# GpSimd's row addition in two halves, the passage into attention reordered, the last unit's normalisation shared

## The edit

- GpSimd's addition of the base rows to the normalised rows, two instructions, is put on both sides of the clamp; for the last unit it waits for the count instead of the slots' rows.
- In the passage, VectorE normalises the first half before it adds the second half's feed-forward, and takes the exponents of unit 1 behind the second half's normalisation; ScalarE's copies follow that order. TensorE's eight idle turns are split into three and five. In the first attention unit the relations are split around a feed-forward, attention of half 0 goes ahead of the next feed-forward, and that of half 1 ahead of turning unit 1.
- For the last unit, ScalarE takes the statistics of the first two tiles, VectorE those of the last two; VectorE normalises columns 0 to 127 first and the others after the slots' rows.
- The parcels are sent by quarters, and VectorE makes its one-hot array behind the parcels, in two parts. Eighteen idle turns become nine.

```diff
+            def add_rows_half(k, b):
+
+                pool.wait_ge(ln_rows[3], k + 1)
+                ins = pool.tensor_tensor(half(x_all, k, b), half(x_all, k, b), half(xn_all, k, b), ALU.add)
+                if b == UB - 1:
+                    ins.then_inc(base_ready, 1)
+
             def add_rows(k):
-
-                pool.wait_ge(ln_rows[3], k + 1)
                 for b in range(UB):
-                    ins = pool.tensor_tensor(half(x_all, k, b), half(x_all, k, b), half(xn_all, k, b), ALU.add)
-                ins.then_inc(base_ready, 1)
+                    add_rows_half(k, b)
...
                 if after(k, 2):
-                    add_rows(k - 2)
+                    add_rows_half(k - 2, 0)
                 if more:
                     at_least_normal(k + AHEAD)
+                if after(k, 2):
+                    add_rows_half(k - 2, 1)
                 if final == UNITS - 1:
...
             pool.memset(f_rows, 0.0).then_inc(zeroed, 1)
-            pool.wait_ge(rows_known, 1)
+            pool.wait_ge(total_int, 1)
             add_rows(UNITS - 1)
...
             scale_half(0, half_step, 8, half_step)
+            root_half(3, 1, ln_moments[1], UNITS, ln_std[1])
+            scale_half(1, ln_shift[1], UNITS - 1, half_step)
             act.wait_ge(prep_done, 1)
             act.copy(qk_w[0][:].rearrange("p e d -> p (e d)"), psum[:, PREP, :]).then_inc(weights_high, 1)
-            root_half(3, 1, ln_moments[1], UNITS, ln_std[1])
-            scale_half(1, ln_shift[1], UNITS - 1, half_step)
...
+            def move_xt_half(k, b):
+                act.wait_ge(xt_turned, UB * k + b + 1)
+                act.copy(xn_t[0][:, :, b, :], psum[:, XT[b], :].rearrange("p (e n) -> p e n", e=DT)).then_inc(xt_moved, 1)
+
             def move_xt(k):
                 for b in range(UB):
-                    act.wait_ge(xt_turned, UB * k + b + 1)
-                    act.copy(xn_t[0][:, :, b, :], psum[:, XT[b], :].rearrange("p (e n) -> p e n", e=DT)).then_inc(xt_moved, 1)
+                    move_xt_half(k, b)
...
             root_half(2, 0, half_step, 15, half_std)
+            move_xt_half(0, 0)
             root_half(2, 1, ln_moments[2], 1, ln_std[2])
-            move_xt(0)
+            move_xt_half(0, 1)
+            move_v(0, 0)
             scale_up(2)
...
             move_qk(0, 1)
+            move_v(0, 1)
             move_q(1)
-            move_v(0, 0)
             scale_up(AHEAD)
...
             high_relations(0, 1)
-            move_v(0, 1)
             for b in range(UB):
...
                     opcodes(slice(0, EARLY), EARLY // UT)
-            root(3, UNITS - 1)
+
+            def spread_last_half():
+
+                act.wait_ge(x3_added, UB * UNITS - 1)
+                act.activation(nmean[:, 0:NT], sums[:, 0:NT], ACT.Copy, scale=-1.0 / D).then_inc(ln_moments[3], 1)
+                act.wait_ge(ln_moments[3], UNITS)
+                for i in range(NT):
+                    ins = act.activation(xn_all[:, UT * (UNITS - 1) + i, :], x_all[:, UT * (UNITS - 1) + i, :], ACT.Square,
+                                         bias=nmean[:, i:i + 1], accum_out=squares[:, i:i + 1])
+                ins.then_inc(ln_squares[3], 1)
+                act.wait_ge(ln_squares[3], UNITS)
+                act.activation(std[:, 3, 0:NT], squares[:, 0:NT], ACT.Sqrt, scale=1.0 / D, bias=eps[:, 0:1])
+
+            spread_last_half()
+            act.wait_ge(ln_moments[2], UNITS + 1)
+            act.activation(std[:, 3, NT:UT], mv[:, NT:UT, 1], ACT.Sqrt, bias=eps[:, 0:1]).then_inc(ln_std[3], 1)
...
-            def relations(k):
+            def relations(k, halves=range(UB)):
                 pe.wait_ge(qk_moved, DT * (k + 1))
                 pe.wait_ge(qk_low, DT * (k + 1))
-                for b in range(UB):
+                for b in halves:
                     for m in range(NT):
...
             ffn_half(1)
-            idle_turns(QK[1], 8)
             for b, rows_in, nth in ((0, half_step, 17), (1, ln_rows[2], 1)):
+                idle_turns(QK[1], 3 + 2 * b)
                 pe.wait_ge(rows_in, nth)
...
             turn_q(1)
+            relations(0, (0,))
             ffn(1)
-            relations(0)
+            relations(0, (1,))
             turn_q(2)
+            attend(0, 0)
             ffn(2)
-            attend(0, 0)
+            attend(0, 1)
             turn_x(1)
-            attend(0, 1)
             sum_squares(0)
...
-                for i in range(GROUP):
-                    h, at = divmod(i, GROUP // 2)
-                    if i in (0, GROUP // 4):
-                        pe.wait_ge(part_onehots, 4 * i // GROUP + 1)
-                    if at == 0:
+                quarter = GROUP // 4
+                for nth, (h, made, of) in enumerate(((0, 0, part_onehots), (1, 0, feats_step), (0, 1, part_onehots),
+                                                     (1, 1, feats_step))):
+                    if made == 0:
                         pe.wait_ge(parcels_ready, h + 1)
-                    mm = pe.matmul(psum[:, ARRIVE, 0:FEATS * SLOTS], near_part[h][:, at, :],
-                                   near_parcels[h][:, at].rearrange("p f t -> p (f t)"), start=i == 0, stop=i == GROUP - 1)
+                    pe.wait_ge(of, made + 1 if of is part_onehots else made + 5)
+                    for at in range(quarter * made, quarter * (made + 1)):
+                        i = quarter * nth + at % quarter
+                        mm = pe.matmul(psum[:, ARRIVE, 0:FEATS * SLOTS], near_part[h][:, at, :],
+                                       near_parcels[h][:, at].rearrange("p f t -> p (f t)"), start=i == 0, stop=i == GROUP - 1)
                 mm.then_inc(parcels_sent, 1)
...
-            idle_turns(SS, 18)
+            idle_turns(SS, 9)
             send_near()
...
             aggregate_half(0, half_step, 14, half_step)
+            normalise_half(2, 0, half_std, 3, half_step, 16, half_step)
             add_ffn_half(0, 1)
             dve.wait_ge(x2_added, 2)
-            normalise_half(2, 0, half_std, 3, half_step, 16, half_step)
             stats_half(1, ln_stats[2])
             aggregate_half(1, ln_stats[2], 1, ln_moments[2])
+            normalise_half(2, 1, ln_std[2], 1, ln_rstd[2], 1, ln_rows[2])
+            low_xt_half(0, 0)
             take_exponents(1)
-            normalise_half(2, 1, ln_std[2], 1, ln_rstd[2], 1, ln_rows[2])
-            for b in range(UB):
-                low_xt_half(0, b)
+            low_xt_half(0, 1)
             add_magic(1)
+            low_v(0, 0)
             low_qk(0, 0)
...
             take_exponents(2)
+            low_v(0, 1)
             add_magic(2)
+            mask_relations(0, 0)
             add_ffn(1)
-            mask_relations(0, 0)
             dve.wait_ge(x2_added, UB * 2)
-            moments(2, 1)
+            statistics(2, 1)
             mask_relations(0, 1)
+            aggregate(2, 1)
             scale_and_shift(2, 1)
-            low_v(0, 0)
-            low_v(0, 1)
             take_exponents(AHEAD)
...
             dve.wait_ge(x3_added, UB * UNITS)
-            moments(3, UNITS - 1, nth=0)
+            for i in range(NT, UT):
+                ins = dve.bn_stats(stats[:, i], tile_of(x_all, UNITS - 1, i))
+            ins.then_inc(ln_stats[3], 1)
+            dve.wait_ge(ln_stats[3], 1)
+            for i in range(NT, UT):
+                ins = dve.bn_aggr(mv[:, i], stats[:, i])
+            ins.then_inc(ln_moments[2], 1)
             nibbles(UNITS - 2)
-            normalise(3, UNITS - 1, lambda i: xn_all[:, UT * (UNITS - 1) + i, :])
+
+            def last_rows(some):
+
+                for i in range(UT):
+                    centre, op = (nmean[:, i:i + 1], ALU.add) if i < NT else (mv[:, i, 0:1], ALU.subtract)
+                    ins = dve.tensor_scalar(tile_of(xn_all, UNITS - 1, i)[:, some], tile_of(x_all, UNITS - 1, i)[:, some],
+                                            centre, rstd[:, 3, i:i + 1], op, ALU.mult)
+                return ins
+
+            dve.wait_ge(ln_std[3], UNITS)
+            dve.reciprocal(rstd[:, 3], std[:, 3]).then_inc(ln_rstd[3], 1)
+            dve.wait_ge(ln_rstd[3], UNITS)
+            last_rows(slice(0, P)).then_inc(ln_rows[3], 1)
             dve.wait_ge(ln_rows[3], UNITS)
...
                 dve.tensor_reduce(sent_late, parcels[:, :, 0:SENT, late], AX.X, ALU.add).then_inc(pick_step, 1)
-                equal(near_part[1], near_i[:, 0, GROUP // 2:GROUP], iota_0)
                 dve.wait_ge(pick_step, 3)
...
                                       parts_of[:, some].unsqueeze(3).to_broadcast(shape), ALU.mult).then_inc(parcels_ready, 1)
+                for h in range(2):
+                    some = slice(h * GROUP // 4, (h + 1) * GROUP // 4)
+                    equal(near_part[1][:, some], near_i[:, 0, GROUP // 2:GROUP][:, some], iota_0).then_inc(feats_step, 1)
...
                     slot_rows()
+                    last_rows(slice(P, D))
                     overflow()
```

## The computation

```python
x = x + gnn(layernorm(x), adj, W, bias)       # (adj @ x) @ W + bias
x = x + ffn(layernorm(x), W)                  # x and W scaled to +-448 and rounded to fp8, then matmul
x = x + attention(layernorm(x), adj, Wq, Wk, Wv)
    # rel = adj.T * (q @ k.T);  rel / norm(rel over m);  rel @ v
x = x + nibble_network(layernorm(x), W, b)
    # mask: columns 0 and 1 >= 0.5; four nibbles = argmax(sixteen columns each > 0.5), from columns 64:96 and 96:128
    # 7 layers of 160 on two positions; 2 * one_hot(result) * mask added to columns 128:160;
    # columns not added to: the layer norm itself
```

## Baseline

| what | us |
|---|---|
| time, median of 3 runs | 448.01 (447.75 to 449.27) |
| the profiled execution: its own time | 447.25 |
| its span in the profile | 445.4 |
| TensorE busy | 411.2 (92%) |
| VectorE busy | 376.3 (84%) |
| ScalarE busy | 326.0 (73%) |
| GpSimd busy | 266.9 (60%) |

### Profiler output for the unedited kernel

The page is one execution under the profiler, slowest core; times in us unless marked ns, Lnnn a source line. Parts: engine busy times, 40 slices in busy tenths (PEclk is TensorE's granted clock), DMA queues, the critical chain, the costliest instruction groups (busy, mean ns, idle before and its releaser), DMA issues.

```text
span 445.4 us, 9501 instructions
## 1 busy us (share of the span) xinstructions
PE 411.2 (92%) x2729; PEld 362.2 (81%) x2729; DVE 376.3 (84%) x1079; ACT 326.0 (73%) x811; POOL 266.9 (60%) x276
## 2 busy tenths in 40 slices
PE   7999999999969779999999999999999999668991
PEld 7788888888858669998989999999999999665550
DVE  4898889897897888999999999999999887995751
ACT  2399788888743658888878898889888887545850
POOL 3543243342603667898889999999998536613405
PEclk9999999999988999999999999999999999969996
DMA  7968000000000000100110111011001111011000
GB/s 241 332 200 251 25 0 0 0 1 0 0 1 1 2 1 1 47 16 32 47 47 0 47 47 38 9 47 47 26 21 47 47 47 49 1 49 47 10 0 13
DMA packets 19509, 20.46 MB, mean 46 GB/s; under 512 B 872, under 2 KB 19360, under 8 KB 19360
## 3 DMA queue, kind: packets, MB, share of 16 engines
q1 hardware_dynamic: 18416, 19.38, 13.3%
q10 hardware_dynamic: 688, 0.66, 0.5%
q0 software_dynamic: 384, 0.19, 0.3%
HBM read 11.74 MB, written 8.49 MB: 45 GB/s over the span
## 4 chain that ended last, share of the span: by engine, by line
PE 73%; DVE 11%; ACT 5%; issue 4%; POOL 3%; DMA 2%; SPq 0%; ACTq 0%; DVEq 0%; POOLq 0%
PE psum L933 12%; PE psum L945 11%; PE psum L1038 9%; PE psum L1072 9%; PE psum L1048 8%; PE psum L1059 6%; PE psum L1020 3%; PE psum L1001 3%; PE psum L1082 2%; PE psum L1167 2%; DMA x_all<-in_x 2%; DVE x_all L1569 2%; PE psum L995 2%; PE psum L916 2%; ACT xn_all L608 1%
## 5 line engine op out<-in xcount | busy, mean ns | idle before, releaser
L441 POOL TENSOR_TENSOR x_all<-x_all,q_rows 128x1024 f32 (+1 forms) x16 | 37.8, 2360 | 64.8 <-DVE buf_w L1321 30.5
L516 POOL TENSOR_TENSOR rel_low<-buf_r,rel_high 128x256 fp32r<-128x256 f32 x64 | 58.3, 932 | 30.1 <-ACT rel_high L737 29.1
L619 ACT ACTIVATE xn_all<-x_all,shift,rstd (+1 forms) x116 | 60.1, 593 | 9.5 <-DVE shift L1356 9.5
L608 ACT ACTIVATE xn_all<-x_all,nmean (+1 forms) x120 | 59.6, 498 | 6.0 <-ACT nmean L716 2.8
L502 POOL TENSOR_TENSOR x_all<-x_all,xn_all (+1 forms) x32 | 44.2, 1401 | 16.3 <-DVE xn_all L1951 12.8
L1297 DVE BATCH_NORM_STATS2 stats<-x_all 128x6 f32 (+1 forms) x124 | 43.3, 410 | 2.2 <-DMA x_all<-in_x 1.9
L494 POOL TENSOR_TENSOR q_rows<-buf_t,buf_m 128x512 bf16<-128x512 f32 x30 | 40.0, 1355 | 8.3 <-DVE buf_t L1532 8.3
L709 ACT ACTIVATE buf_n<-x_all,shift,rstd 128x256 f32 (+1 forms) x60 | 32.7, 594 | 0.0
L729 ACT CAST qk_t_high<-psum 128x512 fp32r<-128x512 f32 x32 | 18.5, 577 | 18.9 <-PE psum L1038 18.9
L485 POOL TENSOR_SCALAR buf_m<-buf_m 128x512 f32<-128x512 f32 x30 | 17.9, 614 | 22.0 <-DVE buf_m L1367 22.0
L933 PE MATMUL psum<-adj_t,buf_n 128*128 128x256 f32 x128 | 29.1, 380 | 0.6 <-DVE buf_n L1342 0.6
(11 more groups left out here) (237 smaller groups left out, 1257.0 us busy)
## 6 DMA issues: line engine op xcount, KB each, us to landing
out<-x_all SPq DMA_DIRECT2D x16, 512.0 KB, 2.9
x_all<-in_x SPq DMA_DIRECT2D x15, 512.0 KB, 4.4
mlp_sb<-in_mlp SPq DMA_DIRECT2D x1, 1255.5 KB, 8.9
x_all<-in_x SPq DMA_DIRECT2D x2, 256.0 KB, 3.5
adj_t<-in_adj_turned ACTq DMA_DIRECT2D x1, 256.0 KB, 3.5
gnn_w_sb<-in_gnn_w ACTq DMA_DIRECT2D x1, 256.0 KB, 4.4
ffn_w_sb<-in_ffn_w SPq DMA_DIRECT2D x1, 256.0 KB, 8.3
q_t<-in_wv_turned SPq DMA_DIRECT2D x1, 256.0 KB, 8.4
```

What stands on the lines that cost most here:

```text
L516: ins = pool.tensor_tensor(rel_t[1][:, b, m], rel_32[:, b, m], rel_t[0][:, b, m].bitcast(F32), ALU.subtract)
L608: ins = act.activation(xn_all[:, UT * k + i, :], x_all[:, UT * k + i, :], ACT.Square, bias=nmean[:, i:i + 1], accum_out=squares[:, i:i + 1])
L619: ins = act.activation(xn_all[:, UT * k + i, :], x_all[:, UT * k + i, :], ACT.Identity, scale=rstd[:, n, i:i + 1], bias=shift[:, n, i:i + 1])
```

## Forecast, written ahead of the run

Three separate places were taken to add, with TensorE busy throughout most attention units: passage 1.6, units 1.1 and tail 2.1 us sum to 4.8 us less, so 443.2 us, range 440.6 to 446.4 us.

## On the chip

Faster: a run takes 1.1% less time than it did.

The changed kernel took 442.65 us (median of 12 runs, 442.01 to 446.27) against 448.67 us of the kernel before on the same chips (12 runs, 447.54 to 449.72). The ratio is 0.9888, with 0.9868 to 0.9908 as its 95% interval: 5.0 us less, worked out on 448.67. The two medians differ by more, 6.0 us.

The account below looks back on a forecast made before the run.

Parts of the forecast that it names:

- Passage: From graph layer to attention: reordering VectorE's work saves about 0.7 us, and with most of TensorE's 1.21 us wait, 1.6 us together.
- Units: Attention units: splitting GpSimd's addition mends four units of about 15.57 us to 14.98; all mended 2.3 us, half counted, 1.1.
- Tail: Behind the last unit: rows 0.7 us, statistics shared with ScalarE 0.5, one-hot array behind the parcels 0.9; together 2.1 us.
- The clock: Network behind the sends: nine idle turns leave TensorE's clock at 0.72; with units unmended 449.7 us; chance of slower 0.07.
- The price: Network's weight loads, 13.95 us, would take 5.4 us longer at clock 0.72, the level ahead of the sends.

## Review

### Why the prediction was right in its sum and wrong in two terms

The prediction was 443.2 us; 442.65 us was measured, against 448.67 us before. The main cause of the gain is shown in two parts. The split of GpSimd's row addition around its clamp, alone in the kernel before, makes all attention units take 14.98 us: units 2 to 13 take 164.8 us instead of 167.15, 2.35 us less. The reordered passage from the graph layer into attention, alone, brings unit 2 1.9 us nearer to the graph layer's end, with five slow units left. The tail behind the last unit brought 1.1 us, up to the arrival of the parcels (the rows gathered for the network), and TensorE's clock took it back, and more, in some executions.

- *Passage: reordering VectorE's work and filling TensorE's waits, counted at 1.6 us.* It was 1.9. Both signs it was counted from came true: the second half's normalisation, no longer beside GpSimd's clamp, took 0.74 us instead of 1.46, and TensorE's wait of 1.21 us before the turning of unit 1 is gone.
- *Units: mending the four units of about 15.57 us, worth 2.3 us and counted at half, 1.1 us.* The mechanism, GpSimd's addition beside VectorE's exponents, was right, and this term was mis-sized: all of it came, 2.35 us. It was halved in case GpSimd stood between the two halves of its addition. It did stand, 0.84 us before the clamp in the unit at 204.77 us, but TensorE is busy for all of the 14.98 us there, so this costs nothing. The prediction saw the whole addition beside the exponents, and half of it still there after the split; the traces show a finer thing, a race between the exponents and the addition's second half, which started within 0.01 us of one another and went either way. The split takes the second half out of the race: the exponents took at most 0.69 us in all eleven units of that stretch instead of up to 1.86, so the slow units had to go in full.
- *Tail: the last unit's shared statistics and halved rows, counted at 0.5 and 0.7 us, and the one-hot array behind the parcels, counted at 0.9 us.* This step failed in size: 1.1 us instead of 2.1. The statistics and the rows together gave 0.55 us instead of 1.2. Up to the end of the statistics 1.0 us was gained, twice what was counted, but the rows gave only 0.3 us: half of the columns took 1.10 us (386.40 to 387.50) where all had taken 1.38. And 0.76 us was lost to the nibble product of unit 14, which stands on VectorE between the statistics and the rows and now ran beside GpSimd's addition: 1.15 us instead of 0.39. With that addition moved away it took 0.39 and the masks came 0.75 us sooner. Taking the one-hot array out of the chain gave 0.55 us instead of 0.9: the parcels came 1.0 us earlier after the mask, but TensorE then waited 0.40 us for the first quarter of the array, which now lies behind the parcels.
- *The clock: nine idle turns instead of eighteen might leave it low for the whole network, named as the strongest way to the other side at 5.4 us and left out of the sum.* It came in part. The price took the mean of 0.72 from the stretch ahead of the sends for the whole network; in the profiled execution the network's first two layers ran at 0.50 to 0.57 and all from 408 us to 432 us at 1.00, and the stretch from the parcels' arrival to the end took 3.28 us longer. Five of twelve executions were of the long kind, 444.8 to 446.3 us; one of them was traced, and for the other four their granted clock over the span, 0.963 to 0.968 against 0.973 to 0.979 of the short ones, says the same. With eighteen turns that stretch was back at its old length and six executions stayed under 442.8 us. How often nine turns fail, and what decides it in one execution, stays open.

The sum of the terms in the profile closes: 445.4 us, less 0.4 for a graph layer that ended earlier (its last addition starts between 114.67 and 116.04 us in the six traces of this case), less 1.9, 2.35 and 1.1, plus 3.28, is 442.9 us, which is the span. That the forecast's sum came so close is luck in part: a term taken too small (units, by 1.25 us) and one taken too large (tail, by 1.0 us) nearly cancel, it started from a median of three runs, 448.01 us, 0.66 us below that of twelve, and the measured median is that of executions in which the clock, as their granted clock has it, mostly held.

### What to carry to other kernels

When a loop's iterations come in two lengths, compare the durations of each instruction between a long and a short one: one operation that takes 0.69 us or 1.86 us names the collision, and moving its rival by one place can mend every iteration. When work on the critical engine is made shorter, look at what the other engines now do beside it: here 0.75 us of a gain of 1.3 us went to a neighbour's addition that had been harmless. Idle matmuls that hold the clock are part of the timing of what follows; cut them only with several executions in view, since one profile shows one outcome.

### What the runs showed of the hardware

VectorE's exponents and GpSimd's addition, starting within 0.01 us of one another, went now one way and now the other within a single execution (the exponents lost in four units of eleven in the kernel before, in five with only the passage reordered), and the loser took 0.5 us (addition) to 1.2 us (exponents) longer.

TensorE's granted clock was 0.50 to 0.52 while the matmuls ahead of the sends and the nine idle turns kept it busy for 5.5 us (388.37 to 393.85 us), 1.00 in the sends (to 396.09 us, busy for 1.84 of 2.24 us), 0.66 on average to 399.29 us (busy for 2.63 of 3.20 us) and 0.50 to 403.20 us. With eighteen turns it was 1.00 from 391.50 us on, under the turns, and stayed there through a stretch with 1.43 of 2.00 us busy. Nine turns do not always end so: with GpSimd's addition for unit 14 moved, it was 0.50 from 391.5 to 393.5 us, 0.98 to 396.0 us and 1.00 from there to 425 us, through 1.43 of 2.00 us busy as well.
